# Filler matmuls, own buffers for the way in of two attention streams, and outer passes joined into two groups

**Trace summary.** One profiled execution on the slowest core, in us unless ns is written; L12 is line 12 of the kernel. 1 busy time (PEld: TensorE's weight loads), 2 busy tenths in 40 slices (PEclk: granted clock), 3 DMA queues, 4 the chain that ended last, 5 costly groups with the idle time before them and its releaser, 6 DMA issues. The chain is left out here.

```text
span 6420.1 us, 110568 instructions
## 1 busy us (share of the span) xinstructions
PE 5656.0 (88%) x38530; PEld 3859.1 (60%) x38530; DVE 4582.8 (71%) x16189; ACT 3720.6 (58%) x9249; POOL 2157.1 (34%) x3076
## 2 busy tenths in 40 slices
PE   5889988898998989989898998999999898899966
PEld 3566566665566666566665665666666665666643
DVE  1477877677886777867777776777867778877774
ACT  2455656555665655656555665656666556666642
POOL 0233333333333333333233332333333333333332
PEclk7798889899898988888898898988889989999976
DMA  2000000000000000000000000000000000000000
GB/s 83 4 4 8 5 10 6 6 6 6 8 6 7 7 6 6 6 10 4 8 6 6 8 6 6 8 5 8 6 10 4 6 8 6 8 6 8 3 4 5
DMA packets 29383, 53.45 MB, mean 8 GB/s; under 512 B 8146, under 2 KB 9811, under 8 KB 27987
## 3 DMA queue, kind: packets, MB, share of 16 engines
q1 hardware_dynamic: 28770, 45.73, 2.3%
HBM read 37.33 MB, written 8.39 MB: 7 GB/s over the span
## 5 line engine op out<-in xcount | busy, mean ns | idle before, releaser
L965 DVE MATCH_REPLACE8 wk<-m,wk 128x256 f32<-128x256 f32 x2048 | 822.0, 409 | 0.0
L986 POOL TENSOR_SCALAR mx<-m 128x2 f32<-128x2 f32 x512 | 119.6, 234 | 1934.4 <-DVE wk L965 1929.3
L961 DVE MAX8 m<-wk 128x8 f32<-128x256 f32 x2048 | 758.6, 412 | 0.0
L407 DVE TENSOR_REDUCE m_nm<-bankM 128x2 f32<-128x512 f32 x1024 | 652.4, 682 | 83.7 <-PE bankM L397 82.7
L922 ACT ACTIVATE t_pr<-t_pr,t_nm 128x256 f32<-128x256 f32 x1024 | 463.9, 504 | 382.6 <-POOL t_pr L995 382.4
L732 ACT ACTIVATE xk_area<-bankH,xb 64x256 f32<-64x256 f32 x1024 | 480.0, 469 | 348.4 <-PE bankH L638 330.2
L456 PE MATMUL bankM<-m_q,m_kT 32*128 32x512 f32 x2048 | 670.8, 739 | 0.0
L995 POOL TENSOR_TENSOR t_pr<-t_pr,sc 128x512 f32<-128x512 f32 x512 | 651.5, 1273 | 40.2
L993 POOL TENSOR_TENSOR t_pr<-wk,sc 128x512 f32<-128x512 f32 x512 | 658.4, 1286 | 0.2 <-PE bankT L498 0.2
L397 PE MATMUL bankM<-m_kT,m_q 32*128 32x256 f32 x4096 | 536.5, 389 | 20.8 <-DVE m_nm L407 13.2
L498 PE MATMUL bankT<-ident,t_pr 128*128 128x128 f32 x2048 | 376.4, 313 | 180.3 <-ACT t_pr L922 175.6
(11 more groups left out here) (208 smaller groups left out, 12166.4 us busy)
## 6 DMA issues: line engine op xcount, KB each, us to landing
xin<-x_in SPq DMA_DIRECT2D x32, 256.0 KB, 3.0
ctxA<-ctx_in SPq DMA_DIRECT2D x32, 256.0 KB, 2.6
ctxB<-ctx_in SPq DMA_DIRECT2D x32, 256.0 KB, 2.9
out<-x SPq DMA_DIRECT2D x32, 256.0 KB, 2.0
w<-w_w SPq DMA_DIRECT2D x2, 1024.0 KB
xwq<-w_xwq SPq DMA_DIRECT2D x1, 1024.0 KB
xwk<-w_xwk SPq DMA_DIRECT2D x1, 1024.0 KB
xwv<-w_xwv SPq DMA_DIRECT2D x1, 1024.0 KB
```

The source lines that it names most:

```text
L407: nc.vector.tensor_reduce(b["nm"][:, i % 2, 2 * (i // 2) + x, :], banks[u % 4][:].rearrange("p (j s) -> p j s", j=2), AX.X, ALU.max, negat ...
L961: link.inc(nc.vector.max(top, src[:, t, :]))
L965: m = nc.vector.match_replace(out=wk[:, k, t, :], in_to_replace=take, in_values=src[:, t, :], imm_value=-BIG)
```

**Old kernel.**

| what | value |
|---|---|
| time, median of 3 runs | 6403.34 us (6392.08 to 6405.6) |
| the profiled execution | 6421.89 us, span 6420.1 us |
| TensorE matmul busy | 5656.0 us, 88% |
| VectorE busy | 4582.8 us, 71% |
| ScalarE busy | 3720.6 us, 58% |
| GpSimd busy | 2157.1 us, 34% |
| mean granted clock of TensorE | 0.877 |
| HBM traffic | 7 GB/s over the span |

**Task.**

```python
x = x + latent_attention(layernorm(x))                   # m: 16 heads of 16, rotary, rank-64 keys and values
x = x + head_attention(layernorm(x), ctx)                # h: 16 heads of 64, each token attends across its heads
x = x + routed_ffn(layernorm(x))                         # h: the best 128 of 256 tokens, 256 -> 1024 -> 256
x = x + topk_attention(layernorm(x))                     # t: 16 heads of 16; 25 scores of a row kept, the rest 0, softmax
x = x + context_attention(layernorm(x), ctx, lengths)    # c: 16 heads of 16, keys masked by length
x = x + layernorm(x) @ ternary(weight).T + bias          # c
```

**Patch.** Four things change.

- **Fillers.** At fixed places in each TensorE stream, 0, 1 or 2 extra 128x128x128 matmuls on a weight are issued; nothing reads their result. A table gives the number for each stream, lap and place.
- **Way in.** The first norm of m and of c (norms 0 and 4) gets small buffers of its own (`lnF`), which lie in one of the probability buffers of the attention. The banks are dealt out anew, so that the projections at the start of one stream use banks 0 and 1 while the end of the other uses banks 2 and 3.
- **Outer passes.** The first pass stays alone; the next two become one block of two laps, and the passes behind the loop one block of four. Streams enter and leave by lap (`first`, `last`), without a barrier between.
- **Late weights.** The loads of the other weights are issued in the first pass, and the ternary weight is made inside that pass, as a stream `s`.

All four order tables are new.

```diff
+FILL = {"t": ["00020100", "02000011"],
+        "h": ["10011000100", "10001001000"],
+        "c": ["02", "12"],
+        "m": ["110", "010"]}
+FILL_FIRST = {"t": ["02221000"],
+        "h": ["21122000220", "22221000002"],
+        "m": ["020", "100"]}
+FILL_LAST = {"t": ["22200100", "22201000", "22222222"],
+        "h": ["12000121000", "22222011000"],
+        "c": ["10", "00", "12", "12"],
+        "m": ["000"]}
...
-        latT = lnM["xn"][:, 0, :]
+        lnF = dict(st=sb("lnF_st", [P, NT, 6]), mv=sb("lnF_mv", [P, NT, 2]), rs=sb("lnF_rs", [P, NT]),
+                   xn=bufM["pT"][0][:, 0, :].rearrange("p (t d) -> p t d", t=NT), xT=bufM["pT"][0][:, 1, :].rearrange("p (d s) -> p d s", d=ND))
+        latT = lnF["xn"][:, 0, :]
...
-                for n in WEIGHTS:
-                    if n in w and n not in FIRST:
-                        sp.dma_start(w[n][:], w_in[n]).then_inc(s_w2, 16)
-                        others.append(n)
...
+        def load_others(sp):
+            for n in others:
+                sp.dma_start(w[n][:], w_in[n]).then_inc(s_w2, 16)
+            sp.dma_start(xq_area[XD:XD + 8, :], w_in["groupq"]).then_inc(s_group, 16)
+            sp.dma_start(xk_area[XD:XD + 8, :], w_in["groupk"]).then_inc(s_group, 16)
+            sp.wait_ge(s_w2, 16 * len(others))
+            sp.wait_ge(s_group, 32)
+        def setup_pe(pe):
+            pe.wait_ge(s_set, n0 + 1)
+            nc.tensor.matmul(bankH[0][:, 0:1], ones[:], tern[:, 0:1], start=True, stop=True).then_inc(s_sum, 1)
+            yield
+        def setup_dve(dve):
+            dve.wait_ge(s_w2, 16 * len(others))
...
+        def here(letter):
+            return letter in first and first[letter] <= lap["n"] <= last[letter]
         def at(s, v):
-            return s, v + lap["n"] * COUNTS[name_of(s)]
+            name = name_of(s)
+            return s, v + (lap["n"] - first[owner(name)]) * COUNTS[name]
         def past(eng, *names):
             for n in names:
-                if lap["n"]:
-                    eng.wait_ge(g[n], lap["n"] * COUNTS[n])
+                o = owner(n)
+                before = min(lap["n"], last[o] + 1) - first[o] if o in first else 0
+                if before > 0:
+                    eng.wait_ge(g[n], before * COUNTS[n])
+        def fill(letter, place, to):
+            table = {"loop": FILL, "first": FILL_FIRST, "last": FILL_LAST}.get(lap["of"], {})
+            if letter in table:
+                for _ in range(int(table[letter][lap["n"] - first[letter]][place])):
+                    nc.tensor.matmul(to, w["xwq"][:, 0, 0:P], w["xwq"][:, 1, 0:P], start=True, stop=True)
...
         def tensor_h(pe):
             for n, what in enumerate(TURNS):
-                bank = bankH[n % 2]
+                bank = bankH[1 - n % 2]
                 yield
                 if n == 0:
-                    past(pe, "md_x3", "ctxA_in")
-                if n >= 2:
+                    past(pe, "md_yff", "ctxA_in")
+                elif n == 1:
+                    past(pe, "md_x3")
+                else:
...
                     yield
                     pe.wait_ge(*at(g["hm_pt"], q + 1))
+                    fill("h", q, bankH[1][:, D:D + P])
...
                 yield from at_values(pe, "spa", b, bankT[0], i)
+                fill("t", i, bankT[1][:, 0:P])
...
                     if masked:
                         pe.wait_ge(*at(g["mask_row"], 1))
+                elif i == 1 and masked:
+                    past(pe, "mla_x")
+                elif i == 1 and here("c"):
+                    pe.wait_ge(*at(g["lin_o"], 1))
                 elif i >= 2:
...
-            yield from at_out_pe1(pe, n, b, bankM, 2)
+                if i in (2, 6):
+                    fill("c" if masked else "m", i // 4 + (not masked), bankM[2][:, S:S + P])
+            yield from at_out_pe1(pe, n, b, [bankM[3], bankM[2]], 2)
             yield from at_out_pe2(pe, n, b, bankM[2])
         def scalar_at(act, n, bias=None):
...
         def tensor_c(pe):
             b = bufM
             yield
-            past(pe, "mla_x")
+            past(pe, "mla_pv")
             pe.wait_ge(*at(g["ctxB_in"], 16))
             project_T(bankM[0], w["cwk"], ctxB, g["crs_k"])
             project_N(bankM[1], ctxB, w["cwv"], g["crs_v"])
-            yield from ln_pe(pe, 4, lnM, bankM[2])
+            yield from ln_pe(pe, 4, lnF, bankM[0], free=g["crs_kT"])
             yield
             pe.wait_ge(*at(g["ln4_xT"], 1))
-            pe.wait_ge(*at(g["crs_kT"], 1))
-            project_T(bankM[0], w["cwq"], lnM["xT"], g["crs_q"])
+            pe.wait_ge(*at(g["crs_va"], 1))
+            project_T(bankM[1], w["cwq"], lnF["xT"], g["crs_q"])
             yield from tensor_at(pe, "crs", True)
             yield
             pe.wait_ge(*at(g["crs_onT"], 1))
-            project_N(bankM[0], b["onT"], w["cwo"], g["crs_y"])
-            yield from ln_pe(pe, 5, lnM, bankM[1])
+            project_N(bankM[3], b["onT"], w["cwo"], g["crs_y"])
+            yield from ln_pe(pe, 5, lnM, bankM[2])
             yield
             pe.wait_ge(*at(g["ln5_xT"], 1))
-            project_N(bankM[2], lnM["xT"], weff, g["lin_y"])
+            project_N(bankM[3], lnM["xT"], weff, g["lin_y"])
...
-            past(dve, "spa_x", "mla_x")
-            yield from ln_dve(dve, 4, x4, lnM)
+            past(dve, "spa_x", "ln0_xn")
+            yield from ln_dve(dve, 4, x4, lnF)
...
+            past(dve, "mla_pv")
+            ln_dve2(dve, 4, x4, lnF)
             yield from vector_at(dve, "crs")
...
         def tensor_m(pe):
             b = bufM
-            yield from ln_pe(pe, 0, lnM, bankM[0])
+            yield from ln_pe(pe, 0, lnF, bankM[0])
             yield
             pe.wait_ge(*at(g["ln0_xT"], 1))
+            fill("m", 0, bankM[1][:, S:S + P])
             for d in range(ND):
-                last = nc.tensor.matmul(bankM[1][:, 0:S], w["wlat"][:, d, :], lnM["xT"][:, d, :], start=(d == 0), stop=(d == ND - 1))
+                last = nc.tensor.matmul(bankM[1][:, 0:S], w["wlat"][:, d, :], lnF["xT"][:, d, :], start=(d == 0), stop=(d == ND - 1))
             last.then_inc(g["lat_ps"], 1)
-            project_T(bankM[0], w["wq0"], lnM["xT"], g["mla_q"])
+            project_T(bankM[0], w["wq0"], lnF["xT"], g["mla_q"])
             yield
             pe.wait_ge(*at(g["latT"], 1))
-            if mode["c"]:
-                pe.wait_ge(*at(g["lin_o"], 1))
             for e in range(ND):
-                last = nc.tensor.matmul(bankM[2][:, e * S:(e + 1) * S], w["wkb"][:, e * P:(e + 1) * P], latT, start=True, stop=True)
+                last = nc.tensor.matmul(bankM[1][:, e * S:(e + 1) * S], w["wkb"][:, e * P:(e + 1) * P], latT, start=True, stop=True)
             last.then_inc(g["mla_k"], 1)
+            yield
+            pe.wait_ge(*at(g["mla_qT"], 2))
             for t in range(NT):
-                last = nc.tensor.matmul(bankM[1][:, t * D:(t + 1) * D], latT[:, t * P:(t + 1) * P], w["wvb"][:], start=True, stop=True)
+                last = nc.tensor.matmul(bankM[0][:, t * D:(t + 1) * D], latT[:, t * P:(t + 1) * P], w["wvb"][:], start=True, stop=True)
             last.then_inc(g["mla_v"], 1)
             yield from tensor_at(pe, "mla", False)
             yield
             pe.wait_ge(*at(g["mla_onT"], 1))
-            project_N(bankM[0], b["onT"], w["wo0"], g["mla_y"])
+            project_N(bankM[3], b["onT"], w["wo0"], g["mla_y"])
...
-            yield
-            ln_dve2(dve, 0, xin, lnM)
+            if here("c"):
+                dve.wait_ge(*at(g["ln4_xn"], 2))
+            yield from ln_dve(dve, 0, xin, lnF)
+            yield
+            if here("c"):
+                dve.wait_ge(*at(g["crs_pv"], 8))
+            ln_dve2(dve, 0, xin, lnF)
             yield from vector_at(dve, "mla")
             yield
...
-        passes(m=0, loaded=True)
-        setup_rest()
-        passes(m=1, h=0)
-        passes(m=2, h=1, t=0)
+        rest = nb - loops * LAPS
+        passes("start", m=(0, 0, 0))
+        passes("first", m=(1, 0, 1), h=(0, 0, 1), t=(0, 1, 1))
         with nc.Fori(0, (loops - 1) * LAPS + 1, LAPS) as i:
-            passes(LAPS, m=i + 3, h=i + 2, t=i + 1, c=i)
-        for i in range(loops * LAPS, nb - 3):
-            passes(m=i + 3, h=i + 2, t=i + 1, c=i)
-        passes(h=nb - 1, t=nb - 2, c=nb - 3)
-        passes(t=nb - 1, c=nb - 2)
-        passes(c=nb - 1)
+            passes("loop", m=(i + 3, 0, LAPS - 1), h=(i + 2, 0, LAPS - 1), t=(i + 1, 0, LAPS - 1), c=(i, 0, LAPS - 1))
+        spans = dict(h=(nb - rest + 2, 0, rest - 3), t=(nb - rest + 1, 0, rest - 2), c=(nb - rest, 0, rest - 1))
+        if rest > 3:
+            spans["m"] = (nb - rest + 3, 0, rest - 4)
+        passes("last", **spans)
```

More of the change, by code:

```diff
@@ L54, in runs @@
     return "".join(t[0] * int(t[1:] or 1) for t in text.split())
-ORDER_ONE = {
+ORDER_START = {
+    "pe": runs("m21 s m99"), "act": runs("m99"), "dve": runs("m20 s m99"), "pool": runs("m99"),
+}
+ORDER_FIRST = {
     "pe": runs("""
```

(154 more changed lines are left out.)

53 lines of the change are left out of this document (23 added, 30 removed).

**After the run.** Faster: a run takes 3.8% less time than it did.

The kernel after takes 6158.99 us (median of 10 runs, 6128.93 to 6166.04), beside 6401.31 us of before in the same comparison: 0.9617 of it, with a 95% interval of 0.9593 to 0.9641. The profiled executions span 6147.4 and 6420.1 us; these 272.7 us are split here.

A forecast was written before the change was run, and what follows sets the result against it. The prediction took the loop as bound by TensorE and its clock, the edges by latency. From 6403 us it took 126 for the loop and 78 for the edges: 6199, said as 6205 us, range 6080 to 6345.

The forecast's parts named there:

- The loop, forecast -126 us: In the 14 iterations: less low-clock loss and idle time, net of the fillers' cost, saves 9 us an iteration, 126 us.
- That the loop was bound by TensorE's clock: In the loop: TensorE busy 90% at mean clock 0.89, so 85 us an iteration run at the low level.
- a third of the loss: In the loop: about a third of the low-clock loss, at most 42 us an iteration, returns: 14 us.
- That the fillers, with the earlier entry of the latent and context streams, lift the clock: In the loop: 22 extra small matmuls an iteration and earlier stream entry remove 14 us of low-clock loss an iteration.
- The fillers' price: In the loop: 22 small matmuls an iteration at 313 ns cost at most 6.9 us, 96 us in all.
- The strongest way to the other side: Whole kernel: fillers lift no clock, cost 96 us; new order opens 50 us of waits, against 78 saved: about 6470; slower 0.09.
- Idle time in the loop: In the loop: the fillers and earlier stream entry remove some 2 us of TensorE idle time an iteration.
- Ahead of the loop: Before the loop, 428 us: late weights 17 us, dropped setup block some 6, and 15 more estimated from the first group.
- the late weights and the dropped setup block: At the kernel's start: loading late weights in the first pass returns about 17 us, dropping the separate setup block some 6.
- the joined passes: In the first group of passes, ahead of the loop: joining lets sparse attention start when its input is ready, 15 us.
- Behind the loop: In the last group of passes, 591 us: joining lets one batch's sparse attention start when its input is ready, 40 us.

**Why the prediction was right in size and wrong in cause.**

The forecast was 6205 us in a range of 6080 to 6345; 6158.99 was measured. The time came near partly by luck: the forecast was 90 us short on the loop's gain and 22 us too high outside it, and the two partly offset each other. By parts:

- **The loop, forecast -126 us, measured -216 in the profiled executions.** The main cause is the new order of the loop together with the separate buffers and banks that let it run without new waits. With no filler at all the change made the loop 198 us shorter (5401.0 to 5202.7), with the same number of product records and 272 us less time in them. Neither half does it alone: the kernel before with the new order took 1.0098 of its time (1.0056 to 1.0140), 190 us less busy but 184 us more idle in the loop; the kernel after with the old order in the loop, its buffers and fillers kept, held only 30 of the 216 us.
- **That the loop was bound by TensorE's clock: right.** The low level was put at 85 us an iteration; counted, it was 1160 / 14 = 83 us. It fell to 40 us an iteration, and the mean clock from 0.89 to 0.95. The forecast let a third of the loss come back, 14 us an iteration; 24 came back (half of the 673 us of busy time at the low level that went, over 14 iterations). This is the term that was too small.
- **That the fillers, with the earlier entry of the latent and context streams, lift the clock: the step that failed.** Without any filler the clock in the loop was 0.94 and the time 6148.87 us; the fillers added alone to the kernel before left it at 1.0018 of its time (0.9963 to 1.0074). With the latent stream's entry put back behind the context stream, the loop was still at 0.94: the earlier entry saves waits. What carried the clock was the new interleaving of the whole lap, with the buffers under it: it did away with the falls of more than 13 us, which held 793 of the 1160 low us before and none after (102 without the fillers). The fillers do shorten the low time, by some 120 us when added alone, but what they return they use up.
- **The fillers' price, forecast 96 us in the loop: borne out, though its basis was shaky.** It was taken from the mean record of a transpose, 313 ns, while a filler is two records. These overlap with each other and with their neighbours: the 308 fillers' records cover 136.6 us, 0.44 each, and 96.0 us of it, 0.31 each, are covered by nothing else.
- **The strongest way to the other side**, fillers that lift no clock and an order that opens waits, was half true for the parts: the new order alone did open waits (184 us of idle time), and the separate way in closed part of them: 71 us for the context stream's last addition, and with it the overlap at the handover. Moving the latent stream's first steps back behind the context stream's end cost 111 us of loop, 78 of it idle time. The wait for the feed-forward's routing, 133 us, stayed open.
- **Idle time in the loop, forecast 2 us less an iteration, measured 2 us more** (522 to 547 us over 14).
- **Ahead of the loop, forecast -38 us, measured -42.** The first product starts at 19.36 us instead of 33.47, and the load of the next batch, early in the second pass, is issued at 90.39 instead of 109.81 us, so 19 us come from the late weights and the dropped setup block, where 23 were forecast; the joined passes, forecast at 15, would bring the other 23. That is one execution: two further kernels with the same code ahead of the loop reached it at 364.4 and 379.0 us, so these parts are uncertain by some 20 us.
- **Behind the loop, forecast -40 us, measured -14.** The last batch's sparse attention, from its values to its result, takes 137 us before (6203.2 to 6339.8) and 132 after (5932.2 to 6063.8), and its context stream 80 and 84. Beside that sparse attention only the context stream of the batch before still runs (its result is written out at 6287.4 and 6044.4 us), in both kernels, and beside the last context stream nothing does; joining passes did not shorten these 216 us, and only the 374 us ahead of them gave 12. The 40 us had been read off a slice of this very stretch (6260 to 6340), in which TensorE idles 36 of 80 us; 27 of them end with that attention's own probabilities, a wait within one batch.

On TensorE's clock the Trainium skill's page "TensorE: Matmul & The Clock Gate" tells, in its section "HAM oscillation — how this bites in real kernels", of a kernel whose engine waits for a transfer ahead of each group of products, loses the full clock in each of these waits and starts each group at the low one. The trace agrees in part: a fall follows a wait here too, a shorter one and for another engine (1.00 us ahead of 881.5 us). It shows a second thing, which in this kernel was the larger: behind that wait, with no further one, the clock stayed at 0.50 for 27 us of products mostly on narrow strips. The change cut the time spent low by 52% and the falls by 21% only (111 to 88). Why the long falls went under the new order stays open. In the loop of before, 128x128 products were 11% of TensorE's record time in them, against 35% in the whole loop, but no run changed only what TensorE runs behind a fall.

**What to carry to other kernels.**

An order table and the buffers that it runs on are one change: the order alone made this kernel 1% slower, the buffers (with the fillers) under the old order gave no more than the fillers alone, and order and buffers together took 198 us off the loop. Where the busiest engine's clock moves, split its stretch into busy and idle time before and after: the same products in less time say clock, less idle time says waits, and a change can win one and lose the other. Check it with the granted clock: busy time less half of the busy time at the low level came out at 4314 to 4326 us here for the same products, whatever the order. A filler has to be priced by what it adds to the engine's busy time (some 96 us here), not by its records alone; in a loop that is 90% busy, that ate what it returned. And one profiled execution is one draw: the mean clock of all runs says whether it was a typical one.

**What the hardware showed that was not expected.**

The clock stayed at its low level while TensorE was busy without a gap: 27 us from 883 to 910 us in the loop of before, mostly with products on strips of 32 and 72 rows or 32 columns. The wait ahead of this fall was 1.00 us long. The kernel before spread more from run to run (6368.28 to 6428.45 us in the first comparison) than the kernel after (6128.93 to 6166.04).
